# Output norm, feed-forward norm and last sum with tokens on partitions

**Trace summary.** The page is one execution under the profiler, slowest core; times in us unless marked ns, Lnnn a source line. Parts: engine busy times, 40 slices in busy tenths (PEclk is TensorE's granted clock), DMA queues, the critical chain, the costliest instruction groups (busy, mean ns, idle before and its releaser), DMA issues.

```text
span 91.0 us, 1637 instructions
## 1 busy us (share of the span) xinstructions
PE 81.5 (90%) x510; PEld 59.2 (65%) x510; DVE 66.0 (73%) x195; ACT 53.1 (58%) x168; POOL 31.1 (34%) x62
## 2 busy tenths in 40 slices
PE   4989999899997898999999998999999868979960
PEld 1236887477765696888776666599899545655630
DVE  1438767666776759977794998797999955797760
ACT  4000496438515048999799978991596636804830
POOL 7420599000000099200010020087876820426410
PEclk9999999999999999999999999999999999999999
DMA  0899400000000006919500000000000000000003
GB/s 18 253 300 371 176 0 0 0 7 0 0 4 0 0 0 176 285 36 277 160 0 0 0 0 0 7 0 0 0 0 4 0 4 7 0 0 4 0 7 109
DMA packets 5561, 5.01 MB, mean 55 GB/s; under 512 B 304, under 2 KB 5040, under 8 KB 5552
## 3 DMA queue, kind: packets, MB, share of 16 engines
q1 hardware_dynamic: 5408, 4.77, 16.8%
q10 hardware_dynamic: 144, 0.13, 0.4%
HBM read 3.59 MB, written 1.31 MB: 54 GB/s over the span
## 4 chain that ended last, share of the span: by engine, by line
PE 55%; DVE 20%; ACT 10%; issue 6%; POOL 6%; POOLq 0%; DVEq 0%; ACTq 0%
PE bank L886 7%; PE bank L1068 6%; PE bank L894 5%; POOL vacc L279 4%; PE bank L1087 3%; ACT p L401 3%; DVE st L507 3%; PE bank L879 3%; DVE nmax L700 2%; PE bank L1005 2%; PE bank L982 2%; PE bank L1148 2%; PE bank L1035 2%; PE bank L927 2%; DVE mv L511 2%
## 5 line engine op out<-in xcount | busy, mean ns | idle before, releaser
L368 ACT ACTIVATE p<-bank,nmax 128x256 f32<-128x256 f32 x32 | 14.8, 485 | 1.2 <-DVE nmax L700 1.0
L279 POOL TENSOR_TENSOR vacc<-vacc,p 128x240 f32<-128x240 f32 (+1 forms) x16 | 10.8, 675 | 6.8 <-ACT p L401 5.1
L886 PE MATMUL bank<-wa,p 128*128 128x128 f32 x80 | 12.5, 275 | 0.3 <-ACT pT L375 0.3
L700 DVE TENSOR_REDUCE nmax<-bank 128x2 f32<-128x512 f32 x16 | 10.7, 680 | 2.6 <-PE bank L1068 2.6
L239 POOL TENSOR_TENSOR rs<-ve,mhalf 128x2 f32<-128x2 f32 x8 | 5.6, 694 | 17.7 <-DVE ve L514 17.7
L886 PEld LDWEIGHTS bank<-wa,p 128*128 128x128 f32 x80 | 9.3, 140 | 2.6 <-issue 0.9
L894 PE MATMUL bank<-warm 128*128 128x512 bf16 x28 | 9.6, 467 | 1.2 <-DVE warm L520 1.2
L259 POOL TENSOR_SCALAR qh<-q,wb 128x256 f32<-128x256 f32 x8 | 4.5, 587 | 15.9 <-DVE q L687 15.9
L1148 PE MATMUL bank<-convw,fsh 128*128 128x128 f32 x72 | 9.0, 275 | 0.0
L1148 PEld LDWEIGHTS bank<-convw,fsh 128*128 128x128 f32 x72 | 8.7, 192 | 0.2
L1068 PE MATMUL bank<-k,qh 128*128 128x256 f32 x32 | 8.2, 383 | 0.4 <-ACT p L368 0.4
(11 more groups left out here) (204 smaller groups left out, 173.8 us busy)
## 6 DMA issues: line engine op xcount, KB each, us to landing
wc<-in_pack_c SPq DMA_DIRECT2D x1, 649.0 KB, 7.4
wb<-in_pack_b SPq DMA_DIRECT2D x1, 612.0 KB, 6.2
tapw<-in_taps SPq DMA_DIRECT2D x1, 576.0 KB, 8.3
stack_q<-stacks_q SPq DMA_DIRECT2D x2, 256.0 KB, 3.5
stack_k<-stacks_k SPq DMA_DIRECT2D x2, 256.0 KB, 3.9
stacks_q<-parts_q SPq DMA_DIRECT2D x2, 192.0 KB, 2.4
stacks_k<-parts_k SPq DMA_DIRECT2D x2, 192.0 KB, 2.7
wa<-in_pack_a SPq DMA_DIRECT2D x1, 320.0 KB, 5.1
```

The costliest lines, as they stand in the source:

```text
L279: nc.gpsimd.tensor_add(vacc[b][:, oy, ox], vacc[b][:, oy, ox], vprod[n - 1][:, iy, ix]).then_inc(s["vsum_d"], 1)
L368: nc.scalar.activation(p2[u % P2_RING][:, t, :], tiles(bank[u % S2_BANKS])[:, t, :], ACT.Exp, bias=nmax2[b][:, h, t:t + 1], accum_out=sum2 ...
L700: nc.vector.tensor_reduce(nmax2[b][:, h, :], tiles(bank[u % S2_BANKS]), AX.X, ALU.max, negate=True).then_inc(s["max2_d"], 1)
L886: last = nc.tensor.transpose(tiles(dst)[:, i, t * 128:(t + 1) * 128], src[:, t, i * 128:(i + 1) * 128], ident)
```

**Old kernel.**

| what | value |
|---|---|
| median of the runs | 92.56 us |
| the profiled execution | 92.77 us, span 91.0 us |
| TensorE busy with matmuls | 81.5 us (90%) |
| VectorE busy | 66.0 us (73%) |
| ScalarE busy | 53.1 us (58%) |
| GpSimd busy | 31.1 us (34%) |
| granted TensorE clock | full in all 40 slices |
| chain that ended last, by engine | PE 55%, DVE 20%, ACT 10%, issue 6%, POOL 6% |

**Reference program.**

```python
f = chan_ln(x, norm_g)                       # x is x3 in the kernel; norm over the channels
q, k, v = dwconv3x3(conv1x1(f, ...), ...)    # three depthwise convolutions
out = linear_attention(q, k, v)
out = silu(out)
out = chan_ln(conv1x1(out, out_w), out_norm_g)     # output norm
x = out + x                                        # x4
hdn = gelu(conv1x1(chan_ln(x, ff_g1), ff_w1))      # feed-forward norm, 256 hidden channels
return conv1x1(chan_ln(hdn, ff_g2), ff_w2) + x     # last sum: y
```

**Patch.** The three operations after the linear attention keep tokens on partitions: the root of each token is then one factor per partition, which VectorE takes as a scalar operand together with the sum. The output norm's weight goes into a second set of weights, `outwg`, made ahead by a transpose, a scaling and a transpose back. A token-wise copy of x3, `x3T`, is taken from the transposes that the statistics of the first norm read. x4 and y are transposed back to channels on partitions, x4 for the hidden product and y for the store.

```diff
 # ahead: ACT, DVE and PE
+            def outwg_evac(b):                       # ACT, after energy_exp(1)
+                act.wait_ge(s["outwg_p"], 1)
+                nc.scalar.activation(outwg[:, :], bank[2][:, 0:C], ACT.Copy)
 def centre_ff_2(b):                                  # DVE
+                nc.vector.tensor_scalar(outwgT[:, :], bank[6][:, HID + C:HID + 2 * C], A("out_norm_g"), None, ALU.mult)
 def ff_mean_2(b):                                    # PE
+                pe.wait_ge(s["outw_c"], 1)
+                nc.tensor.transpose(bank[6][:, HID + C:HID + 2 * C], outwc[:, :], ident)
+            def outwg_transpose(b):                  # PE, after ce_transpose(1), which now waits for outwgT_w too
+                pe.wait_ge(s["outwgT_w"], 1)
+                nc.tensor.transpose(bank[2][:, 0:C], outwgT[:, :], ident)
 def v2_product(b):
+                pe.wait_ge(s["outwg_w"], 1)
 # the token-wise copy of x3, and who waits for it
+            def x3T_evac(b):                         # ACT
+                act.wait_ge(s["ve3_d"], b + 1)
+                nc.scalar.activation(x3T[b][:, :, :], tiles(LA[b], 4)[:, 0:NT, :], ACT.Copy)
-            between = {11: rb2_evac, 17: shift_edges}
+            between = {11: rb2_evac, 15: x3T_evac, 17: shift_edges}
-                             ... (v_products(4, TAPS), 0), (k_exp, 0),
+                             ... (v_products(4, TAPS), 0), (x3T_evac, 1), (k_exp, 0),
 def rb3_spread(b):
                 pe.wait_ge(s["rs3_d"], b + 1)
+                pe.wait_ge(s["x3T_d"], b + 1)
 # output norm, x4
 def y_products(b):
-                nc.tensor.matmul(LC[b][:, 0:N], outwc[:, :], s3[b][:, :])
+                for t in range(NT):
+                    last = nc.tensor.matmul(LC[b][:, t * C:(t + 1) * C], s3[b][:, t * 128:(t + 1) * 128], outwg[:, :])
-            rb4_spread, yc_evac (PE, ACT)
 def x4_sum(b):
-                nc.vector.tensor_mul(x4a[b][:, :], LB[b][:, 0:N], ycg[b][:, :])
-                nc.vector.tensor_add(x4[b][:, :], x4a[b][:, :], x3[b][:, :])
+                for t in range(NT):
+                    nc.vector.scalar_tensor_tensor(x4T[b][:, t, :], tiles(LC[b], 4)[:, t, :], rs3[b][:, 1, t:t + 1], x3T[b][:, t, :],
+                                                   ALU.mult, ALU.add)
+            def x4_transposes(b):                    # PE
+                for t in range(NT):
+                    pe.wait_ge(s["x4T_d"], NT * b + t + 1)
+                    last = nc.tensor.transpose(LA[b][:, t * 128:(t + 1) * 128], x4T[b][:, t, :], ident)
+            def x4_evac(b):                          # ACT
+                nc.scalar.activation(x4[b][:, :], LA[b][:, 0:N], ACT.Copy)
-            x4_stats reads the transposes of x4 in PSUM
+            x4_stats reads x4T
 # feed-forward product, y
-            ff_product_0, rb6_spread, ff_product_1 (PE), rb6_evac (ACT)
+            def ff_product(b):
+                for t in range(NT):
+                    for j in range(2):
+                        last = nc.tensor.matmul(LA[b][:, t * C:(t + 1) * C], hT3[b][:, j, t * 128:(t + 1) * 128], w2c[:, j, :])
 def y_sum(b):
-                nc.vector.tensor_mul(fo[b][:, :], LA[b][:, 0:N], rb4[b][:, :])
-                nc.vector.tensor_add(y[b][:, :], fo[b][:, :], x4[b][:, :])
+                for t in range(NT):
+                    nc.vector.scalar_tensor_tensor(yT[b][:, t, :], tiles(LA[b], 4)[:, t, :], rs3[b][:, 3, t:t + 1], x4T[b][:, t, :],
+                                                   ALU.mult, ALU.add)
+            y_transposes (PE, into LB), y_evac (ACT, into y)
 # orders
-    DVE: (x4_sum, 0), (x4_sum, 1), (x4_stats, 0), (x4_stats, 1), ...
+    DVE: (x4_sum, 0), (x4_stats, 0), (x4_sum, 1), (x4_stats, 1), ...
-    PE: (rb4_spread, 0), (rb4_spread, 1), (h_products, 0), (h_products, 1), ...
+    PE: (x4_transposes, 0), (x4_transposes, 1), (h_products, 0), (h_products, 1), ...
-    PE, end: (ff_product_0, 0), (rb6_spread, 0), (ff_product_1, 0), (ff_product_0, 1), (rb6_spread, 1), (ff_product_1, 1)
+    PE, end: (ff_product, 0), (ff_product, 1), (y_transposes, 0), (y_transposes, 1)
```

More of the change, by code:

```diff
@@ L82, in build @@
         outws = sb("outws", [128, 2])
+        outwgT, outwg = sb("outwgT", [128, C]), sb("outwg", [128, C])
         w1c = sb("w1c", [128, HID])
@@ L152, in build @@
         th, s3 = per_batch("th", [128, N]), per_batch("s3", [128, N])
-        ycg, x4a, x4 = per_batch("ycg", [128, N]), per_batch("x4a", [128, N]), per_batch("x4", [128, N])
+        x3T, x4T, yT = (per_batch(n, [128, NT, C]) for n in ("x3T", "x4T", "yT"))
+        x4 = per_batch("x4", [128, N])
         h3, hT3 = per_batch("h3", [128, NT, HID]), per_batch("hT3", [128, 2, N])
-        rb4, fo, y = per_batch("rb4", [128, N]), per_batch("fo", [128, N]), per_batch("y", [128, N])
+        y = per_batch("y", [128, N])
         bank = [ctx.enter_context(nc.psum_tensor(f"bank{i}", [128, 512], fp32)) for i in range(8)]
@@ L190, in build @@
             x3_d x3T_p ve3_d rs3_d mean3_p xc3_d rb3_p f_d k3m_d ek_d ekT_p ekT_d v3_d qs_d eq_d qn_d qT_p qT_d
-            ctx_p cm_d o3_p th_d s3_d yc_p yT_p ycg_d ve4_d rs4_d rb4_p x4_d x4T_p ve5_d rs5_d h_p h_d ve6_d
-            rs6_d rb6_p rb6_d hT_p hT_d ff_p y_d emb_p emb_d v2_zeroed table_set stored part_d rest_d parts_d spilled
+            ctx_p cm_d o3_p th_d s3_d yg_p yT_p x3T_d ve4_d rs4_d x4_d x4T_d x4t_p ve5_d rs5_d h_p h_d ve6_d
+            rs6_d hT_p hT_d ff_p yT_d yt_p y_d outwgT_w outwg_p outwg_w emb_p emb_d v2_zeroed table_set stored part_d rest_d parts_d spilled
             stacks0_in stacks1_in max2_d k1x1_p v1x1_p vprod_d vsum_d v3_p q3_p""".split()
@@ L342, in pamT_evac @@
                 nc.scalar.activation(pamT[b][:, :, :], tiles(bank[4 * b], 4)[:, 0:NT, :], ACT.Copy).then_inc(s["pamT_d"], 1)
+            def outwg_evac(b):
+                act.wait_ge(s["outwg_p"], 1)
+                nc.scalar.activation(outwg[:, :], bank[2][:, 0:C], ACT.Copy).then_inc(s["outwg_w"], 1)
             def energy_exp(b):
@@ L351, in _ @@
                              (rb0_evac, 1), (k1_evac, 0), (v1_evac, 0), (k1_evac, 1), (exps1, 0), (exps1, 1), (v1_evac, 1), (rb1_evac, 0),
-                             (p1T_evac, 1), (rb1_evac, 1), (pamT_evac, 0), (pamT_evac, 1), (energy_exp, 0), (energy_exp, 1)):
+                             (p1T_evac, 1), (rb1_evac, 1), (pamT_evac, 0), (pamT_evac, 1), (energy_exp, 0), (energy_exp, 1), (outwg_evac, 0)):
                 stage(b)
@@ L429, in o3_tanh @@
                 nc.scalar.activation(th[b][:, :], LA[b][:, 0:N], ACT.Tanh, scale=0.5).then_inc(s["th_d"], 1)
-            def yc_evac(b):
-                act.wait_ge(s["yc_p"], b + 1)
-                nc.scalar.activation(ycg[b][:, :], LC[b][:, 0:N], ACT.Copy, scale=A("out_norm_g")).then_inc(s["ycg_d"], 1)
+            def x3T_evac(b):
+                act.wait_ge(s["ve3_d"], b + 1)
+                nc.scalar.activation(x3T[b][:, :, :], tiles(LA[b], 4)[:, 0:NT, :], ACT.Copy).then_inc(s["x3T_d"], 1)
+            def x4_evac(b):
+                act.wait_ge(s["x4t_p"], b + 1)
+                nc.scalar.activation(x4[b][:, :], LA[b][:, 0:N], ACT.Copy).then_inc(s["x4_d"], 1)
             def gelu_table(b):
@@ L449, in hT_evac, with y_evac @@
                 nc.scalar.activation(hT3[b][:, :, :], tiles(LC[b]), ACT.Copy).then_inc(s["hT_d"], 1)
-            def rb6_evac(b):
-                act.wait_ge(s["rb6_p"], b + 1)
-                nc.scalar.activation(rb4[b][:, :], LB[b][:, 0:N], ACT.Copy).then_inc(s["rb6_d"], 1)
+            def y_evac(b):
+                act.wait_ge(s["yt_p"], b + 1)
+                nc.scalar.activation(y[b][:, :], LB[b][:, 0:N], ACT.Copy).then_inc(s["y_d"], 1)
             def first_parts(b):
@@ L479, in _ @@
                     between[u](0)
-            for stage, b in ((rs2_widen, 1), (v_products(0, 4), 0), (rb2_evac, 1), (v_products(4, TAPS), 0), (k_exp, 0),
+            for stage, b in ((rs2_widen, 1), (v_products(0, 4), 0), (rb2_evac, 1), (v_products(4, TAPS), 0), (x3T_evac, 1), (k_exp, 0),
                              (shift_edges, 1), (v_products(0, 2), 1), (q_exp, 0), (v_products(2, TAPS), 1), (ekT_evac, 0),
@@ L483, in _ @@
                              (k_exp, 1), (q_exp, 1), (ekT_evac, 1), (v3_evac, 1), (qT_evac, 1), (o3_tanh, 0),
-                             (o3_tanh, 1), (gelu_table, 1), (yc_evac, 0), (yc_evac, 1), (gelu, 0), (gelu, 1), (hT_evac, 0),
-                             (hT_evac, 1), (rb6_evac, 0), (rb6_evac, 1)):
+                             (o3_tanh, 1), (gelu_table, 1), (x4_evac, 0), (x4_evac, 1), (gelu, 0), (gelu, 1), (hT_evac, 0),
+                             (hT_evac, 1), (y_evac, 0), (y_evac, 1)):
                 stage(b)
@@ L589, in centre_ff_2 @@
                                                    ALU.mult, ALU.add).then_inc(s["w2c_w"], 1)
+                nc.vector.tensor_scalar(outwgT[:, :], bank[6][:, HID + C:HID + 2 * C], A("out_norm_g"), None, ALU.mult).then_inc(s["outwgT_w"], 1)
             def x1_sum(b):
```

(53 more changed lines are left out.)

**After the run.** Slower: a run takes 0.53% more time than it did.

The changed kernel takes 93.26 us (median of 43 runs), against 92.64 us of the kernel before (42 runs): ratio 1.0053, 95% interval 1.0035 to 1.007. It is half a per cent slower, within the 2% band, where 91.7 us was forecast. In some executions of either kernel the mean granted clock is 0.98 instead of 1.00 and the time about 1 us longer; the medians count all of these, the ratios only some.

The account below looks back on a forecast made before the run. The prediction took the kernel's end to be one chain across engines shared by two samples. From 92.56 us it took off 1.6 for the tail and added 0.7 for costs ahead: about 91.7 us, range 90.9 to 92.5.

Parts of the forecast that it names:

- a tail shorter by 1.6 us: Kernel's end, from sample 1's output-norm root on: 1.1 us saved up to its feed-forward root, about 0.5 us after it.
- costs ahead: Before the tail: weight preparation on VectorE plus the x3T copy in ScalarE's queue, together plus 0.7 us.
- last leg: After the feed-forward roots: spread's evacuation and two sums replaced by two operations, a transpose and an evacuation; about 0.5 us saved.
- The scaling of the output weights: One 0.28 us VectorE operation beside the w2c centring, where the chain runs; put at plus 0.15 us.
- The token-wise copy of x3: x3T behind ScalarE's last exponentials delays the roots' spread until near 56.2 us; perhaps 0.55 us lost on the path.
- For sample 1 there was room: Sample 1's x3T copy on ScalarE: the engine was said to have room for it.
- Roots of the feed-forward norm, 1.1 us earlier: Leg from sample 1's output-norm root to its feed-forward root: 3.25 us before, put at 2.2, so 1.1 us saved.
- Yet that should arrive before the roots do: Sample 0's hidden product, queued behind sample 1's transposes on TensorE, was still expected before the feed-forward roots.
- TensorE's queue as the risk: Slower case: TensorE's queue eats the tail's gain and both samples lose 0.95 us at the copy; 94.6 us, chance 0.03.
- what goes (1.25 us) and what comes (1.26): Last leg: evacuation 0.39 and two sums 0.86 go; two operations 0.56, a transpose about 0.3, an evacuation 0.4 come.
- the second sample was said to wait only for its root: Last leg: with the product no longer interleaved with spreads, sample 1 waits only for its root; part of the 0.5 us.

**Why the prediction was wrong.**

The forecast was 91.7 us: a tail shorter by 1.6 us, less 0.7 us of costs ahead of it. Measured were 93.26 us against 92.64. The costs came about as forecast (0.81 us by the two traces), but the tail, from the tanh `th` of sample 0 to the end, gave almost nothing: 0.15 us by the two traces, 0.27 us (92.29 against 92.56 us) in a kernel with the new tail and without the costs ahead. The main cause is the way of x4 to the hidden product: x4 now comes out token-wise, and its transposes and evacuation hold that product back until after the root that GELU also needs. With the transposes and the evacuation left out the kernel took 92.43 us, 0.83 less than the changed kernel (0.84 in the tail by the traces). The other part is the last leg, which gained nothing where 0.5 us was forecast.

**Costs ahead, 0.7 forecast: right.** The two traces differ by 0.81 us where the tail begins. The scaling of the output weights beside the centring of w2c was put at 0.15 and costs about 0.23. The token-wise copy of x3, behind the last exponentials in ScalarE's queue, was put at 0.55: the spread of the roots moved from 55.39 to 56.57 us (0.28 of that from ahead), and with the copy one head earlier the kernel took 92.69 us, 0.57 less. For sample 1 there was room, as forecast: its copy ended at 64.29 us and its root at 64.65.

**Roots of the feed-forward norm, 1.1 us earlier: right.** Counted from the start of the tail, the root of sample 1 started at 6.52 us instead of 7.60. The leg from its root in the output norm to this one took 2.17 us, where 2.2 was forecast.

**"Yet that should arrive before the roots do": this step failed.** The hidden product was taken to be ready before the roots, so that an earlier root would mean an earlier GELU. Before the change this held, because the sum wrote x4 with channels on partitions, as the product reads it. After it x4 comes out token-wise, and the product has to wait for transposes (0.58 us) and an evacuation (0.38), and TensorE then works through the products of both samples (1.74). The root of sample 0 was ready at 82.34 us and its GELU started at 83.47, when the product was. Half of the 1.08 us was lost there, and more by the next evacuation, as the clock-keeping products (0.65 us) and the transposes of the hidden tiles follow in TensorE's queue (0.24 us left). That the transposes and the evacuation are the cause was shown by leaving them out, with the product reading x3 in place of x4: both GELUs started with their roots again, the full 1.08 us reached GELU, and the tail was 0.84 us shorter than in the changed kernel.

The prediction named TensorE's queue as the risk. The trace shows it: x4 of sample 0 was evacuated at 81.49 us, and its product started at 82.33, after the transposes of sample 1. The Trainium skill, "TensorE: Matmul & The Clock Gate", section "Step-by-step: what each phase is for", says that matmuls stay in program order and only weight loads are pulled ahead; the trace agrees. But this order is not the cause: with the product of sample 0 ahead of those transposes the kernel took 93.46 us. Its product came 0.79 us earlier after the start of the tail, but the last GELU ended 0.25 us later, because sample 1 then waited. Without the three clock-keeping products as well it took 93.15, with a full granted clock.

**Last leg, 0.5 us saved: this failed too.** From the start of the feed-forward product to the end took 3.41 us before and 3.50 after. TensorE's part did shorten: 8 passes of 256 columns and four spreading transposes were done 2.44 us after their start before (85.44 to 87.88), the 16 passes of 128 columns take 2.07 now. The first and the last of the old passes (timeline before):

```profile
85.44 0.70 PE L1222 MATMUL bank<-hT,w2c 128*128 128x256 f32 x2
...
87.28 0.60 PE L1225 MATMUL bank<-hT,w2c 128*128 128x256 f32 x2
```

But what follows grew from 0.97 us (two sums, 87.88 to 88.85) to 1.44 (88.07 to 89.51: a sum, a transpose, an evacuation), where the forecast put what goes (1.25 us) and what comes (1.26) as equal. The prediction had counted the evacuation of the spread, 0.39 us, as taken off this path; it ran beside the last passes (87.48 to 87.86), so its going saved nothing. And the second sample was said to wait only for its root: that was ready at 87.16 us, and the sum started at 88.10, after the product. With half of the product left out the kernel took 92.25 us and this leg 2.68, so the leg does go by it. A kernel with the old form of the product in the new tail was not tried, nor was half of that product left out together with the transposes of x4.

**What to carry to other kernels.**

A layout that makes one consumer's factor cheap has to be paid for where the next product reads the other layout (here 0.58 us of transposes and 0.38 of evacuation): follow the tile to its product, and compare that arrival with the arrival of the other input before counting a gain on the latter. When two inputs meet at an operation, shortening the later one saves only up to the slack of the other, and a change that also lengthens the other can use up the rest. A new copy placed in a full in-order queue costs by its place: look for the time in which that engine waits anyway (here one head earlier, 0.57 us).

**What the runs showed of the hardware that was not expected.**

Halving the columns of an fp32 pass about halved its time, although every pass has a weight load of its own. Passes of 256 columns follow each other at 0.215 us (0.43 us for two, chain of waits before):

```profile
86.36 0.43 PE bank L1225 x2
86.79 0.43 PE bank L1222 x2
```

For 128 columns, the product of 16 passes took 2.07 us and the one with half of them left out 1.20, so a further pass costs about 0.11 us (0.87 us for 8). By these two numbers an estimated 0.3 us of the 2.07 goes to the start of the first pass and the end of the last. The weight loads keep up: a single one takes 0.19 us in the trace, but they overlap, and 16 of them take 1.86:

```profile
86.00 1.86 PEld L1248 LDWEIGHTS bank<-w2c,hT 128*128 128x128 f32 x16 [0.49 <-ACT hT L461]
86.01 2.05 PE L1248 MATMUL bank<-w2c,hT 128*128 128x128 f32 x16 [0.25 <-ACT hT L461]
```

The Trainium skill, "TensorE: Matmul & The Clock Gate", section "Back-to-back issue gap", says that in a stream of such pairs the spacing is set by both the load and the matmul; here both follow each other at about 0.11 us, and no run tells which of them sets it.
